# One new order of a cross-attention kernel: learned key, key tiles, last norm, joints and output pieces

## The edit

It does the following:

- Learned key: `learned_key` for the first heads of 1a and 1b is called earlier in GpSimd's queue, ahead of the output bias additions.
- First keys of 1b: both key tiles stand before the norm of 1b's input on TensorE and ScalarE, no longer behind it.
- First round: the third and fourth tiles ahead are exchanged, keys of the next head before the queries of the second half, and both first scores stand before them.
- Last norm: tokens 0 to 511 of the last norm go batch by batch (`last_normalised`, `last_norm`, `last_norm_lo`), the first batch ahead of the last two output tiles; the first two fc1 tiles of the last MLP are made by batch too.
- Joints: in the first layer's tail the order of the tiles changes (the MLP of batch 2 is finished behind the first value tile, one key tile stands behind fc1), and at the very start the first normalisation, the second keys and queries and one value tile change place.
- Output: the second half of fc2 goes to four banks, is added tile by tile, and is stored in pieces: two of two tiles, then four of one.

```diff
@@ -158,6 +158,13 @@
...
+        def ps_batch(b):
+            return ps_score[:, b, 0, :].rearrange("p (c t) -> p c t", c=DC)
+
+        def fc2_bank(t):
+
+            return (ps_score[:, 1, 0, 0:D], ps_score[:, 1, 1, 0:D], ps_trans[:, 0:D], ps_ctx[:, 0:D])[t - NT // 2]
...
@@ -252,13 +259,15 @@
...
         KQ_AT.update({ITEMS - GROUP + k: NKQ + k for k in range(LEAD)})
-        KQ_DONE = {tile: k + 1 for k, tile in enumerate(KQ_TILES)}
+        FIRST_KQ = KQ_TILES[:LEAD] + [KQ_TILES[4], KQ_TILES[3]] + KQ_TILES[5:]
+        KQ_DONE = {which: {tile: k + 1 for k, tile in enumerate(FIRST_KQ if which == "first" else KQ_TILES)}
+                   for which in ("first", "next", "last")}
...
             if which == "first":
-                tiles = KQ_TILES[:2] + values[:AHEAD_V] + KQ_TILES[2:3] + values[AHEAD_V:] + KQ_TILES[3:5]
+                tiles = KQ_TILES[:2] + values[:AHEAD_V] + KQ_TILES[2:3] + values[AHEAD_V:] + FIRST_KQ[3:5]
...
@@ -301,10 +310,12 @@
...
-            order = [("ln0", 0), ("kq", 0), ("v", 0, 0), ("v", 0, 1), ("kq", 1)]
+            order = [("ln0", 0), ("kq", 0), ("v", 0, 0), ("kq", 1), ("v", 0, 1)]
...
                     order.append(("kq", n + 2))
+                if n == NU:
+                    break
...
             last = B - 1
-            order += [("v1", 0), ("ct", last), ("v1", 1), ("o", last), ("v1", 2), ("v1", 3), ("v1", 4), ("ln1", last),
-                      ("k1", 0), ("k1", 1)]
-            order += [("fc1", last, i) for i in range(NB_FC1)] + [("v1", 5), ("fc2", last, 0), ("fc2", last, 1)]
+            order += [("v1", 0), ("fc2", last - 1, 0), ("ct", last), ("fc2", last - 1, 1), ("o", last), ("v1", 1),
+                      ("v1", 2), ("v1", 3), ("ln1", last), ("v1", 4), ("k1", 0)]
+            order += [("fc1", last, i) for i in range(NB_FC1)]
+            order += [("k1", 1), ("v1", 5), ("fc2", last, 0), ("fc2", last, 1)]
...
@@ -417,10 +429,13 @@
...
                                  .rearrange("a p c -> (a p) c")).then_inc(raw_loaded[u % RING], 16)
-            for t in range(2):
-                sp.wait_ge(FFN[1].acc, 2 * (t + 1))
-                sp.dma_start(out_d[:, 4 * t:4 * t + 4, :], x_sb[:, 4 * t:4 * t + 4, :]).then_inc(out_stored, 16)
-            sp.wait_ge(out_stored, 32)
+            for t in range(0, NT // 2, 2):
+                sp.wait_ge(FFN[1].acc, t // 2 + 1)
+                sp.dma_start(out_d[:, t:t + 2, :], x_sb[:, t:t + 2, :]).then_inc(out_stored, 16)
+            for t in range(NT // 2, NT):
+                sp.wait_ge(FFN[1].acc, t - 1)
+                sp.dma_start(out_d[:, t, :], x_sb[:, t, :]).then_inc(out_stored, 16)
+            sp.wait_ge(out_stored, 16 * (2 + NT // 2))
...
@@ -505,13 +520,14 @@
...
                         if b == 0 and j < (GROUP - 1 if last else GROUP):
-                            learned_key(it, j + 1)
+                            learned_key(A, name, it, j + 1)
...
                             value_row(1, (5, 9).index(n), xn[:, :, :].rearrange("p t d -> p (t d)"))
-                        if last and n == ITEMS - 1:
-                            deviations(norm, 0)
-                learned_key(0, 0)
+                        if last and name == "1a" and n == ITEMS - 1:
+                            deviations(3, 0)
+                        if last and name == "1b" and ITEMS - 2 <= n < ITEMS:
+                            first_deviations(4, n - (ITEMS - 2))
...
@@ -577,6 +593,7 @@
...
             even_values_lo(A1, 0, 4)
+            learned_key(A1, "1a", 0, 0)
...
             split_lo(ROUND_L1B, UNITS - 1)
+            learned_key(ATT["1b"], "1b", 0, 0)
...
@@ -622,6 +640,18 @@
...
+            def last_norm(b):
+                L = LN[4]
+                act.wait_ge(cols_scaled, 5)
+                act.wait_ge(L.turned, b + 1)
+                for c in range(DC):
+                    last = nc.scalar.activation(xn_batch(b)[:, c, :], ps_batch(b)[:, c, :], ACT.Identity,
+                                                scale=col("ln1c_w", c), bias=col("ln1c_b", c))
+                last.then_inc(L.h32, 1)
+                act.wait_ge(L.h32, b + 1)
+                nc.scalar.activation(ht_hi[:, :, b * S:(b + 1) * S], xn_batch(b), ACT.Copy).then_inc(L.hi, 1)
...
@@ -736,8 +766,8 @@
...
             kq0_hi(0)
+            kq0_hi(1)
             first_hi_part(ROUND_L0, 5)
-            kq0_hi(1)
...
@@ -771,23 +801,28 @@
...
             A1, last = ATT["1a"], B - 1
+            def tail_keys_hi(half):
+                k = TILE[("k1", half)]
+                act.wait_ge(A0.tile, k + 1)
+                keys_hi(A1, "1a", half, bank0(k))
+            slots_out(NU - 1)
...
             values_hi(A1, 0, 2)
-            values_hi(A1, 0, 3)
...
             split_hi(ROUND_L1A, 7)
+            values_hi(A1, 0, 3)
...
             values_hi(A1, 0, 4)
-            for half in range(2):
-                k = TILE[("k1", half)]
-                act.wait_ge(A0.tile, k + 1)
-                keys_hi(A1, "1a", half, bank0(k))
+            tail_keys_hi(0)
...
                 gelus(last, i)
+            tail_keys_hi(1)
...
@@ -870,8 +905,14 @@
...
                             context(n - 1)
-                        if last and n == ITEMS:
-                            layer_norm(norm + 1, 0)
+                        if last and n == ITEMS and name == "1a":
+                            for half in range(2):
+                                act.wait_ge(ATT["1b"].proj, half + 1 + SEED)
+                                keys_hi(ATT["1b"], "1b", half, bank0(half))
+                            layer_norm(3, 0)
+                        if last and n == ITEMS and name == "1b":
+                            for b in range(2):
+                                last_norm(b)
...
@@ -921,10 +962,27 @@
...
                 dve.wait_ge(L.stats, 8 * (half + 1))
-                dve.wait_ge(L.rstd, half + 1)
+                dve.wait_ge(L.rstd, half + 1 if s < 4 else 3)
...
+            def last_normalised(b):
+                L = LN[4]
+                dve.wait_ge(LN[3].lo, 4)
+                dve.wait_ge(L.stats, 4 * (b + 1))
+                dve.wait_ge(L.rstd, b + 1)
+                for t in (2 * b, 2 * b + 1):
+                    nc.vector.tensor_scalar(xn[:, t, :], x_sb[:, t, :], mv[:, t, 0:1], rstd[:, t:t + 1],
+                                            ALU.subtract, ALU.mult).then_inc(L.norm, 1)
+            def last_norm_lo(b):
+                L, tok = LN[4], slice(b * S, (b + 1) * S)
+                dve.wait_ge(L.hi, b + 1)
+                nc.vector.tensor_tensor(ht_lo[:, :, tok], xn_batch(b), ht_hi[:, :, tok].bitcast(f32),
+                                        ALU.subtract).then_inc(L.lo, 1)
...
@@ -1151,9 +1209,9 @@
...
             statistics(0, 0)
+            first_normalised(0, 0)
...
             scaled_columns()
-            first_normalised(0, 0)
...
             values0(0, 0)
-            values0(0, 1)
...
             queries_shifted(0)
+            values0(0, 1)
...
@@ -1213,24 +1273,27 @@
...
             contexts0(NU - 1)
+            dve.wait_ge(FFN[0].lo, (B - 1) * NB_FC1)
             tail_values(0)
+            second_added(last - 1, 0)
             context0_lo(last)
-            tail_values(1)
-            statistics(2, last - 1)
+            second_added(last - 1, 1)
...
             statistics(1, last)
+            tail_values(1)
+            tail_values(2)
             odd_values_lo(A1, 0, 1)
-            tail_values(2)
+            first_normalised(1, last)
             tail_values(3)
-            first_normalised(1, last)
             odd_values_lo(A1, 0, 3)
+            statistics(2, last - 1)
+            first_norm_lo(1, last)
             tail_values(4)
-            first_norm_lo(1, last)
-            for half in range(2):
-                keys_lo(A1, "1a", half, bank0(TILE[("k1", half)]))
+            keys_lo(A1, "1a", 0, bank0(TILE[("k1", 0)]))
...
                 gelu_hi(last, i)
+            keys_lo(A1, "1a", 1, bank0(TILE[("k1", 1)]))
...
@@ -1249,7 +1312,10 @@
...
                 norm = 4
-                norm_lo(norm, 0)
+                last_norm_lo(1)
+                dve.wait_ge(ATT["1b"].acc, NGROUP * OUTS + SEED)
+                for b in (2, 3):
+                    statistics(norm, b)
...
@@ -1263,12 +1329,18 @@
...
                                                 ALU.subtract).then_inc(N.lo, 1)
-                    for r in range(2):
-                        k, t = 2 * half + r, 4 * half + 2 * r
+                    for t in range(NT // 2 * half, NT):
+                        if half:
+                            dve.wait_ge(LN[norm].biased, t + 1)
+                            dve.wait_ge(N.fc2, t - 1)
+                            nc.vector.tensor_tensor(x_sb[:, t, :], x_sb[:, t, :], fc2_bank(t), ALU.add)\
+                                .then_inc(N.acc, 1)
+                    for r in range(2 - 2 * half):
+                        k, t = r, 2 * r
...
```

(145 more changed lines are left out.)

## What the kernel has to compute

```python
# first layer
x = layer_norm(hidden_states, ln1_w, ln1_b)
q, k, v = x @ q_w + q_b, ctx @ k_w + k_b, ctx @ v_w + v_b        # 16 heads of 16
attn = softmax(where(mask, q @ k.T / sqrt(16), min))
hidden = (attn @ v) @ cproj_w + cproj_b + hidden_states
y = gelu(layer_norm(hidden, ln2_w, ln2_b) @ fc_w + fc_b, approximate=True)
x = hidden + y @ proj_w + proj_b
# second layer
def cross_attention(q_in, kv_in, ...):                           # 16 heads of 128
    kh = concatenate([kh, bias_k]); vh = concatenate([vh, bias_v])   # 257 keys
    return softmax(qh @ kh.T / sqrt(128)) @ vh @ wo + bo
x = x + cross_attention(layer_norm(x, ...), ctx, ...)            # attention "1a"
x = x + cross_attention(layer_norm(x, ...), ctx, ...)            # attention "1b"
return x + gelu(layer_norm(x, ...) @ w_fc1 + b_fc1, approximate=False) @ w_fc2 + b_fc2
```

## Where the time went without the edit

| what | before |
|---|---|
| time, median of 3 | 899.16 us |
| the profiled execution's own time | 899.21 us |
| its span | 897.4 us |
| mean granted TensorE clock | 0.975 |
| PE busy | 825.6 us (92%) |
| DVE busy | 600.7 us (67%) |
| ACT busy | 531.0 us (59%) |
| POOL busy | 357.8 us (40%) |
| last store, issue to landing | 2.9 us for 512 KB |

### Its profile

The page is one execution under the profiler, slowest core; times in us unless marked ns, Lnnn a source line. Parts: engine busy times, 40 slices in busy tenths (PEclk is TensorE's granted clock), DMA queues, the critical chain, the costliest instruction groups (busy, mean ns, idle before and its releaser), DMA issues.

```text
span 897.4 us, 18124 instructions
## 1 busy us (share of the span) xinstructions
PE 825.6 (92%) x6128; PEld 738.2 (82%) x6128; DVE 600.7 (67%) x1167; ACT 531.0 (59%) x1227; POOL 357.8 (40%) x532
## 2 busy tenths in 40 slices
PE   5789988786999999999999987999999999999798
PEld 4667876665899899899989866998999899898697
DVE  4677676274676676677677764766776777676843
ACT  3556454444775677486577544774865776586331
POOL 2453232645443543352355344433533533444400
PEclk9799999999899999999999997999999999999799
DMA  5420001100100010110130000100101100010000
GB/s 192 163 81 16 1 2 37 49 12 1 36 25 24 25 36 13 35 47 12 35 130 25 24 12 12 37 18 31 48 14 37 35 23 23 24 37 1 1 24 25
DMA packets 17721, 31.89 MB, mean 36 GB/s; under 512 B 2417, under 2 KB 6002, under 8 KB 17138
## 3 DMA queue, kind: packets, MB, share of 16 engines
q1 hardware_dynamic: 17074, 26.77, 9.6%
q10 hardware_dynamic: 576, 4.19, 1.2%
HBM read 29.91 MB, written 1.05 MB: 34 GB/s over the span
## 4 chain that ended last, share of the span: by engine, by line
PE 76%; DVE 9%; issue 5%; ACT 5%; POOL 2%; SPq 2%; DMA 0%; ACTq 0%; DVEq 0%; POOLq 0%
PE ps_proj L1392 15%; PE ps_proj L1393 15%; PE ps_proj L1394 15%; PE ps_trans L1418 6%; PE ps_score L1392 4%; PE ps_score L1393 4%; PE ps_score L1394 4%; PE ps_ctx L1392 3%; PE ps_ctx L1393 3%; PE ps_ctx L1394 3%; DVE shift L1049 3%; PE ps_score L1506 1%; PE ps_score L1518 1%; DVE stats L912 1%; DVE pt_lo L1339 1%
## 5 line engine op out<-in xcount | busy, mean ns | idle before, releaser
L461 POOL TENSOR_SCALAR probs<-probs,rden 128x256 f32<-128x256 f32 x256 | 119.5, 479 | 232.2 <-DVE rden L947 231.6
L630 ACT ACTIVATE probs<-ps_score,nmax 128x257 f32<-128x257 f32 x256 | 118.2, 471 | 9.5 <-DVE nmax L941 9.5
L432 POOL TENSOR_TENSOR w_lo<-w_raw,w_hi 128x512 fp32r<-128x512 f32 x72 | 93.2, 1296 | 68.1 <-ACT w_hi L609 68.1
L867 ACT ACTIVATE pt_hi<-ps_trans 128x512 fp32r<-128x512 f32 x128 | 76.9, 601 | 45.7 <-PE ps_trans L1418 45.4
L1339 DVE TENSOR_TENSOR pt_lo<-ps_trans,pt_hi 128x512 fp32r<-128x512 f32 x128 | 87.7, 685 | 19.5 <-ACT pt_hi L867 19.4
L941 DVE TENSOR_REDUCE nmax<-ps_score 128x2 f32<-128x514 f32 x128 | 86.7, 677 | 9.0 <-PE ps_score L1394 8.9
L1392 PE MATMUL ps_proj<-ht_hi,w_lo 128*128 128x512 f32 (+1 forms) x192 | 81.4, 424 | 8.3 <-issue 3.7
L1392 PE MATMUL ps_score<-kt_hi,qt_lo 128*128 128x258 f32 x256 | 73.7, 288 | 8.8 <-POOL kt_lo L487 8.8
L1418 PE MATMUL ps_trans<-ident,probs 128*128 128x128 f32 x512 | 77.1, 273 | 4.9 <-DVE pt_lo L1339 4.7
L718 ACT ACTIVATE v_hi<-tmp 128x512 fp32r<-128x512 f32 x64 | 40.3, 631 | 62.8 <-DVE tmp L1121 62.8
L1392 PE MATMUL ps_ctx<-pt_hi,v_lo 128*128 128x256 f32 x256 | 74.4, 291 | 0.7 <-DVE cx_lo L1305 0.7
(11 more groups left out here) (169 smaller groups left out, 2520.9 us busy)
## 6 DMA issues: line engine op xcount, KB each, us to landing
w_raw<-in_weights SPq DMA_DIRECT2D x86, 256.0 KB, 2.7
vrow<-in_vrows ACTq DMA_DIRECT2D x2, 1024.0 KB, 5.2
x_sb<-in_x SPq DMA_DIRECT2D x4, 256.0 KB, 3.7
ct_raw<-in_ctxt SPq DMA_DIRECT2D x4, 256.0 KB, 4.0
vtmp<-in_vrows ACTq DMA_DIRECT2D x1, 1024.0 KB, 7.0
xn<-in_vrows ACTq DMA_DIRECT2D x1, 1024.0 KB, 8.0
out<-x_sb SPq DMA_DIRECT2D x2, 512.0 KB, 2.9
rows<-in_rows SPq DMA_DIRECT2D x1, 640.0 KB, 5.4
```

What stands on the lines that cost most here:

```text
L432: nc.gpsimd.tensor_tensor(w_lo[:, c:c + UNIT], w_raw[:, u % RING, :], w_hi[:, c:c + UNIT].bitcast(f32), ALU.subtract).then_inc(w_lo_ready, 1)
L461: last = nc.gpsimd.tensor_scalar(e, e, rden[:, n % LIVE, c:c + 1], 1.0, ALU.mult, ALU.mult)
L630: last = nc.scalar.activation(probs[:, n % LIVE, c, 0:width], score_banks(n, width)[:, c, :], ACT.Exp, bias=nmax[:, n % LIVE, c:c + 1], ac ...
L867: nc.scalar.activation(pt_hi[:, n % 2, :], ps_trans[:, :], ACT.Copy).then_inc(A.pt_hi, 1)
```

## Measured

The edit saved 1.2% of the run time.

The changed kernel takes 889.49 us, the median of 4 runs (886.95 to 893.27), against 899.54 us (898.39 to 900.19). The ratio is 0.9881, with a 95% interval from 0.9862 to 0.9900. By that ratio it is 10.7 us faster (9.0 to 12.4); the medians themselves lie 10.1 us apart. That is well under half of the 25.7 us that were forecast. The profiled execution took 887.95 us.

What follows compares the result with a forecast made beforehand. TensorE, busy for 92% of the span, was taken as the bound. Terms of 16 + 2.5 + 6 + 1.5 + 0.7 = 26.7 us, less 1 us for GpSimd's additions, took 899.2 to 873.5 us, between 866 and 883.

Steps and rivals of the forecast that it cites:

- The learned key's wait goes: First two joints: writing the learned key before the bias additions removes two TensorE waits, 8.8 us together; with the clock 16 us.
- it releases the first scores as soon as keys and queries stand: Both attentions: the learned key, written earlier by GpSimd, no longer holds the first scores; part of the 16 us.
- the additions, with a price of 1 us: GpSimd's bias additions still stand ahead of the first normalisation of probabilities and may keep 1 us of the gain.
- The clock: Behind the holes at two joints: some 8 us at 1.2 GHz cost 4 us each, gained once the clock stays up.
- with the hole gone I expect the clock to stay up: First two joints: without the learned key's holes the slow stretches behind them go, worth 4 us each.
- The early keys at the second joint: Second joint: new keys fill part of a 2.6 us wait for xn and shrink the values' waits; counted 2.5 us.
- The last norm by batch: Ahead of the last MLP: waits of about 2.5 and 3.7 us go largely; with the clock 6 us.
- The start: Kernel start: 1.5 us gained of the 2.3 us wait for second keys and queries, which stood behind a weight copy.
- The end: Kernel end: a smaller last add and store cut 0.7 us.
- The prediction's strongest way to the other side: Tail order and key half hold up VectorE and ScalarE, holes only move: about 903 us; chance of slower 0.03.

## Looking back

### Why the prediction was wrong, and where it was right

The main cause of the measured gain, and of its being small, is one: writing the learned key early gave 5.9 us of the 10.7 (alone, in the kernel before, it took 895.1 us against 901.0), and the prediction had counted 16 us for it. These 10 us are two thirds of what was missing.

**The learned key's wait goes (8.8 us in two waits).** The wait went, but only half of the time did. Behind GpSimd's block of bias additions (3.2 us) stood not only the key but also VectorE: its queue has a wait for all those additions ahead of the first maximum. With the key early, the first scores of the second attention started at 534.0 us, and VectorE took their maximum only at 538.4, as the additions ended. With the key alone, the first maximum came 2.4 us earlier at the first joint (from the first layer to the first attention) and 1.8 at the second (from the first attention to the second). With that wait moved down to the first output tile, where the additions are first needed, the first maximum of the second attention came another 2.0 us earlier, and the joint with its eight items took 64.5 instead of 67.5 us, of which 1.0 may be the clock's (1.00 for 0.94 in the items). So the step "it releases the first scores as soon as keys and queries stand" was right and led to nothing more than the next holder. The prediction did name the additions, with a price of 1 us; at joint 2 they cost 2 to 3.

**The clock (4 us at each of two joints).** This is the step that failed most, and in two ways. First, "with the hole gone I expect the clock to stay up": with the key alone it did at the first joint (1.00 in the eight items, for 0.87), but at the second the hole had only changed its name, to a wait of 4.8 us behind the maximum, and the clock fell behind it as before (0.88, for 0.89). In the changed kernel it was 1.00 and 0.94. Second, where it stayed up it gave back less than 4 us. The clocks of 0.87 and 0.89 in the kernel before mean 7.2 and 6.0 us at the lower level among the eight items, so 3.6 and 3.0 us at most; the rest of the slow stretch lay ahead of the first maximum, around the hole, which the sum had counted already. With the key alone the items behind the first joint took 26.1 instead of 27.8 us, 1.7 of these 3.6; with the wait moved down as well, the items behind the second took 26.9 instead of 27.3, 0.4 of 3.0, and TensorE waited there for 3.8 us, for the low parts of the norm and of the queries, where it had waited 0.9.

That does not make the lower clock free. The same instructions, the eight items of the first attention, took 26.4 us at a clock of 1.00 and 27.9 at 0.94 in two profiles, and 26.8 and 28.3 in two others: 3.4 us at the lower level cost 1.5 us, close to the half that the prediction charged. Why it cost so much less in the kernel before is a reading of these traces that no run isolates: there the slow stretch lay over the first 6 to 7 us behind the maximum, where at full clock TensorE waits for the low parts; in those pairs it began about 6 us behind it.

**The early keys at the second joint (2.5 us).** Their bank wait was foreseen and came, 1.8 us. The gain didn't: with the keys put back behind the norm, the first maximum of the second attention came 1.0 us earlier, not 2.5 later, and though most of that may be the clock's (1.00 there, 0.96 with the early keys), the early keys' lead was gone before the clock fell. The values behind the keys are held by GpSimd's low part of value tile 0, which started 24.2 us behind the last maximum of the first attention, as before the change (24.1). Put ahead of the learned key and two bias additions in GpSimd's queue, it started at 22.6, and the first maximum came 1.3 us earlier; that kernel, with VectorE's wait moved down as well, took 884.8 us.

**The last norm by batch (6 us with the clock).** The front part was right: the first fc1 product came 6.2 us earlier by the last maximum, and the clock of the ten us that had 0.53 was 1.00. Then 4.0 us were given back. VectorE normalises the four tiles of the second half, 3.4 us, ahead of the first gelu split in both kernels. Before, it began 0.2 us ahead of the first fc1 product; now it begins 5.8 us behind it, after the statistics of those tiles, and TensorE waits 3.2 us for it inside fc1. Before, the fc1 half had run at a clock of 0.85 without a gap. 2.2 us were left. No run took this apart; it is read from the two traces.

**The start (1.5 us).** Nothing came. The second scores started at 18.6 instead of 24.2 us, but the products behind them then waited 4.4 us for weights that arrived when they had before, and the third scores started at 33.0 instead of 32.8. The kernel with the learned key alone, which has the old start, reached the mark at the end of batch 1's MLP after 144.7 us, the five kernels with the new start after 143.9 to 145.3, the kernel before after 143.4.

**The end (0.7 us)** was undersized: 1.5 us in the trace, as the last addition fell from 0.69 to 0.42 us and the last store from 2.9 to 1.7. No run tried it alone.

**What the sum left out:** the new order of the first layer's tail, 2.6 us in the profile of the changed kernel. The same stretch took 67.8 and 70.5 us in the two kernels with the old order and 65.2 to 68.1 in those with the new one, so the size is uncertain, and it wasn't tried by itself. The prediction's strongest way to the other side had this new order hold up the queues, which the shorter stretch doesn't show. But what it said of the joints, that the holes only move and the clock falls as often as before, is what happened at the second one with the key alone.

The parts of the traces are -0.5 for the start, 2.6 for the tail, 2.4 and 1.4 at joint 1 and its items, 2.3 and -0.6 at joint 2 and its items, 3.7 from the last maximum on: 11.3 us, the difference of the spans.

### What to carry to other kernels

When a wait is to be removed, read who else waits for the block that stood in front of it, on every engine's queue: here VectorE waited for the same additions, and the hole only changed its name. Price a slow stretch of the clock by where it lies: among full work the 3.4 us at the lower level cost 1.5 us here, but right behind a gap, with the pipeline still filling, the kernel that ran 6 us at it was only 0.4 us slower than one that ran none, in which TensorE waited for other engines instead. Don't count the slow time inside a gap beside the gap. And when an engine is made early, ask which queue feeds the tile after the next: a lead that ends at an unchanged queue is worth little.

### What was not expected of the hardware

The times of the changed kernel spread over 6.3 us (886.95 to 893.27), those of the kernel before over 1.8. The profiles show slow stretches of TensorE's clock in other places from kernel to kernel where the instructions are the same. Two windows, 150 to 190 us, of the kernel before and of the kernel with the learned key alone, which differ in nothing up to there:

```profile
150.00:190.00 40.00, 31.58 (x288) 25.31 (x288) 20.41 (x46) 18.22 (x33) 20.09 (x20) 1.00 0.13 41
```

```profile
150.00:190.00 40.00, 31.62 (x284) 26.11 (x281) 17.43 (x41) 17.89 (x31) 17.89 (x17) 0.91 0.14 41
```

The granted clock was 1.00 in one and 0.91 in the other, and the stretch around them (from the MLP of batch 1 to the last addition of the first layer) took 67.8 and 70.5 us. The Trainium skill, "TensorE: Matmul & The Clock Gate", section "What's actually happening", says that the moment at which the clock changes depends on a phase that is not tied to the kernel's start; these runs agree with it in that the slow stretches move, but none of them shows the phase itself. A theory that differs from its rival by 3 us is told apart here by the distance of marks in the traces, with the clock of each stretch beside it, not by the times.

GpSimd and VectorE slow each other. The same split of 128x512 weights on GpSimd took 1.77 us beside VectorE's subtractions of the norm and 1.27 without them, a cast of 4 columns 0.65 against 0.20 us; two such subtractions of VectorE (the low part of the norm) took 2.38 us beside the split, 1.81 beside the bias additions and 1.28 alone:

```profile
518.84 2.38 DVE L993 TENSOR_TENSOR ht_lo<-xn,ht_hi 128x512 fp32r<-128x512 f32 x2
```

The Trainium skill, "GPSIMD Engine Reference", section "1. Specifications", says that the two share their interfaces to SBUF, with contention when a VectorE instruction has two SBUF inputs, as this subtraction has; the trace agrees.
